# Graph layer on one core: ScalarE builds the last selection matrices, column numbers come in fours, and table work is moved

**Trace summary.** One profiled execution on the slowest core, in us unless ns is written; L12 is line 12 of the kernel. 1 busy time (PEld: TensorE's weight loads), 2 busy tenths in 40 slices (PEclk: granted clock), 3 DMA queues, 4 the chain that ended last, 5 costly groups with the idle time before them and its releaser, 6 DMA issues. The chain is left out here.

```text
span 2704.1 us, 54160 instructions
## 1 busy us (share of the span) xinstructions
PE 2226.7 (82%) x12062; PEld 1745.0 (65%) x12062; DVE 1899.5 (70%) x4557; ACT 1406.1 (52%) x2232; POOL 1676.1 (62%) x1608
## 2 busy tenths in 40 slices
PE   5587677777787888888888888889999999968766
PEld 4465555655565676667676666777777777746545
DVE  7275676877765777777777767777777777746588
ACT  5476455665666455655655555556666665510012
POOL 1447676777777776776766656667777777740000
PEclk9798888999988999999999999999999999989988
DMA  8837685434434666665555666666666666548734
GB/s 276 219 87 226 213 286 165 156 127 154 129 126 130 212 192 206 197 202 186 183 177 168 210 210 200 200 217 199 201 199 194 203 194 200 178 150 231 216 104 131
DMA packets 371577, 503.89 MB, mean 186 GB/s; under 512 B 69201, under 2 KB 295153, under 8 KB 371474
## 3 DMA queue, kind: packets, MB, share of 16 engines
q1 hardware_dynamic: 281474, 277.54, 35.3%
q0 software_dynamic: 76272, 211.67, 23.5%
q10 hardware_dynamic: 13728, 13.67, 1.6%
HBM read 313.34 MB, written 189.37 MB: 186 GB/s over the span
## 5 line engine op out<-in xcount | busy, mean ns | idle before, releaser
L662 POOL DMA_INDIRECT by_node<-work,target x784 | 834.5, 1064 | 376.8 <-issue 218.9
L648 POOL DMA_INDIRECT work<-hn_tab,dst_c x784 | 820.2, 1046 | 273.3 <-issue 227.5
L972 PE MATMUL z3a<-a_p,f_p 128*128 128x512 f32 x1176 | 403.2, 452 | 40.0 <-DVE a_p L1274 39.9
L1274 DVE TENSOR_TENSOR a_p<-stage,a_p 128x512 fp32r<-128x512 f32 x392 | 264.1, 690 | 201.5 <-ACT a_p L775 153.6
L953 PE MATMUL wa<-f_p,a_p 128*128 128x256 f32 x2352 | 388.7, 315 | 0.0
L792 ACT ACTIVATE stage<-z3a,fb_sb 128x512 f32<-128x512 f32 x196 | 134.8, 688 | 455.4 <-PE z3a L972 455.4
L953 PE MATMUL wb<-f_p,a_p 128*128 128x256 f32 x2352 | 354.3, 297 | 0.0
L953 PEld LDWEIGHTS wa<-f_p,a_p 128*128 128x128 f32 x2352 | 340.6, 210 | 11.9 <-issue 2.2
L972 PE MATMUL z3b<-a_p,f_p 128*128 128x512 f32 x1176 | 341.2, 399 | 0.0
L953 PEld LDWEIGHTS wb<-f_p,a_p 128*128 128x128 f32 x2352 | 310.6, 193 | 15.1
L972 PEld LDWEIGHTS z3a<-a_p,f_p 128*128 128x128 f32 x1176 | 225.3, 197 | 142.5 <-issue 65.8
(11 more groups left out here) (194 smaller groups left out, 3928.0 us busy)
## 6 DMA issues: line engine op xcount, KB each, us to landing
x_sb<-by_node SPq DMA_DIRECT2D x264, 528.0 KB
work<-dist SPq DMA_DIRECT2D x196, 128.0 KB
work<-env_d SPq DMA_DIRECT2D x196, 128.0 KB
by_node<-zeros SPq DMA_DIRECT2D x126, 132.0 KB, 3.0
by_node<-zeros SPq DMA_DIRECT2D x8, 1716.0 KB, 18.5
by_node<-zeros SPq DMA_DIRECT2D x4, 3300.0 KB, 28.2
by_node<-zeros SPq DMA_DIRECT2D x49, 264.0 KB
work<-hn_tab,dst_c POOLq DMA_INDIRECT x784
```

Source lines behind the costliest of these rows:

```text
L648: pool.indirect_dma_start(out=hn_g[q][j // 2][:, (j % 2) * HID:(j % 2 + 1) * HID], out_offset=None, in_=hn_tab, in_offset=bass.IndirectOff ...
L662: pool.indirect_dma_start(out=by_node, out_offset=bass.IndirectOffsetOnAxis(ap=target[q][:, j:j + 1], axis=0), in_=mrow[q][:, j, :], in_of ...
L972: i = nc.tensor.matmul(z3[m][:], f2_p[wi][:, kk, m * P:(m + 1) * P], a2_p[c1][ai][:, kk, :], start=kk + term == 0, stop=kk + term == 3)
L1274: V.tensor_tensor(a2_p[k % 2][1][:, m, :], a2[m], a2_p[k % 2][0][:, m, :].bitcast(F32), ALU.subtract).then_inc(done, 1)
```

**Starting point.**

- median of 3 runs: 2694.7 us (2691.38 to 2702.92)
- the profiled execution: 2705.84 us, span 2704.1 us
- granted TensorE clock, mean: 0.942
- busy in the span: PE 82%, DVE 70%, POOL 62%, ACT 52%
- first reading of a column number (sums start): 883.3 us
- last scatter issued, all landed: 2405.1 us, about 2408 us
- first statistics of the second layer norm: 2585.5 us

**Reference program.**

```python
h = relu(layernorm(x))                                   # per node
env = 0.5 * (cos(d * pi / 10) + 1) * (d < 10)            # d = edge_weight
rbf = exp(-0.5 * ((d[:, None] - centers) / (abs(widths) + 1e-5)) ** 2) * env[:, None]
r = silu(rbf @ rbf_w1 + rbf_b1) @ rbf_w2 + rbf_b2
W = silu(silu(r @ filt_w1 + filt_b1) @ filt_w2 + filt_b2) @ filt_w3 + filt_b3
msg = (h[dst] @ node_w + node_b) * W                     # gather, per edge
agg = segment_sum(msg, src, num_segments=6250)           # sum by node
out = layernorm(h + agg) * ln_g + ln_b
return x + out * sigmoid(out @ gate_w + gate_b)
```

**Patch.**

- The last part's blocks are rounded up to one tile, not two: it has 57 quads, not 69. Each tile's sum is added singly to `agg`; before, two tiles were accumulated together and added once.
- In the last part ScalarE builds the picks as relu(1 - (row - column)^2), and six load buffers take the place of three; the first three of the part are loaded as soon as the scatters have landed.
- Four column numbers are loaded by one call, without run-time checks.
- Of the pairs of bulk places, part 2 has 18 in iterations 14 to 16 and 8 in 17 to 20 (before: two in each of 14 to 26), and part 3 two in each of 21 to 33 (before: three in each of 27 to 35).
- Node groups 0 and 1 are normalised singly, the rest in pairs; some set-up work moves between batches, and the first clearing of the table is divided otherwise between SyncE and GpSimd.

```diff
-ALIGN = (P, P, P, 2 * P)
-QUADS = (69, 69, 57, 69)
+ALIGN = (P, P, P, P)
+QUADS = (69, 69, 57, 57)
 RING = 3
+DEEP = 2 * RING
-N_POOL_ZERO = 21
+N_POOL_ZERO = 17
+SP_ZERO = 16
-BULK = {1: (UNROLLED, 3), 2: (HALF_WAY, 2), 3: (FIRST[2], 3)}
+BULK = ((1, UNROLLED, 3, 0, 9), (2, HALF_WAY, 6, 0, 3), (2, PH_IT, 2, 18, 4), (3, PH_IT + 4, 2, 0, 13))
...
+        BATCHES = ((0,), (1,), (2, 3), (4, 5), (6, 7), (8, 9))
...
             landed(N_SUPER)
+            for i in range(RING, DEEP):
+                load(Q_FIRST[3] + i - RING, i)
+            for i in range(RING):
+                sp.wait_ge(seg_ready, 4 * (Q_FIRST[3] - RING + i + 1))
+                load(Q_FIRST[3] + RING + i, i)
...
+            def row_of(m, i, n):
+                slot = (i + RING) % DEEP
+                act.wait_ge(ph_in[slot], 16 * (n + 1 + (IN_LOOP if slot < RING else 0)))
+                act.sem_inc(act_pass, 1)
+                act.activation(row_f[i % 2], ph[slot][:, :, HID].bitcast(I32), ACT.Copy).then_inc(row_ready, 1)
+
+            def last_pick_of(m, i, n, more=True):
+                act.wait_ge(row_ready, m + 1)
+                act.wait_ge(last_pick, m + AHEAD)
+                act.sem_inc(act_pass, 1)
+                for e in range(4):
+                    o = act.activation(off[:, e, :], iota_f[:], ACT.Square, bias=row_f[i % 2][:, e:e + 1], scale=-1.0)
+                o.then_inc(off_ready, 1)
+                if more:
+                    row_of(m + 1, (i + 1) % DEEP, n + (i + 1) // DEEP)
+                act.wait_ge(off_ready, m + 1)
+                act.wait_ge(seg_ready, 4 * m + 4 * (Q_FIRST[3] - RING + 1))
+                act.sem_inc(act_pass, 1)
+                act.activation(pick[i % RING], off, ACT.Relu, bias=1.0, scale=-1.0).then_inc(last_pick, 1)
...
+            def columns_of(q):
+
+                return nc.values_load_multi_w_load_instructions(
+                    win_row[0:1, bass.ds(q * 4, 4)], engines=[mybir.EngineType.DVE], min_val=0, max_val=NB * HID, skip_runtime_bounds_check_because='the table holds no column beyond the spare one')[1]
...
-            def add(tile, bank, half, together=False):
-
-                at = ve.value_load(win_row[0:1, bass.ds(tile, 1)], min_val=0, max_val=NB * HID)
+            def add(tile, at, bank, half):
+
                 node = agg[:, bass.ds(at, HID)]
                 ve.wait_ge(seg_ready, tile - half + 2)
                 ve.wait_ge(add_ready, tile + AHEAD)
-                V.tensor_tensor(node, node, bank[:, half * HID:(half + 1) * HID], ALU.add).then_inc(add_ready, 1 + together)
+                V.tensor_tensor(node, node, bank[:, half * HID:(half + 1) * HID], ALU.add).then_inc(add_ready, 1)
...
+            def last_sums(first, slot):
+                cols = columns_of(first)
+                for e in range(4):
+                    add(first * 4 + e, cols[e], last_bank[(4 * slot + e) // 2 % 6], e % 2)
```

More of the change, by code:

```diff
@@ L71 @@
 N_TILES = 4 * N_QUADS
-SPARE = (N_TILES + 5 * NB) * P
+SPARE = (N_TILES + 4 * NB) * P
 LATER = 16 * FIRST[1]
@@ L197, in build @@
         ph = [x_sb[:, i * 4 * ROW:(i + 1) * 4 * ROW].rearrange("p (t c) -> p t c", t=4) for i in range(RING)]
+        ph += [work[:, i * 4 * ROW:(i + 1) * 4 * ROW].rearrange("p (t c) -> p t c", t=4) for i in range(DEEP - RING)]
+        OFF = 4 * ROW * (DEEP - RING)
+        off = work[:, OFF:OFF + 4 * P].rearrange("p (t n) -> p t n", t=4)
+        row_f = [work[:, OFF + 4 * P + 4 * i:OFF + 4 * P + 4 * i + 4] for i in range(2)]
         def groups(t, first, n=SLOTS, at=0):
@@ L284, in build @@
         bulk_done = sem("bulk_done")
-        ph_in = [sem(f"ph_in{i}") for i in range(RING)]
+        ph_in = [sem(f"ph_in{i}") for i in range(DEEP)]
         pick_ready = sem("pick_ready")
+        last_pick = sem("last_pick")
+        row_ready = sem("row_ready")
+        off_ready = sem("off_ready")
+        act_pass = sem("act_pass")
         seg_ready = sem("seg_ready")
@@ L419, in build @@
         TERMS = ((0, 0), (0, 1), (1, 0))
-        ROUNDS = {g: -(-PAIRS // per) for g, (first, per) in BULK.items()}
-        BULK_END = {g: BULK[g][0] + ROUNDS[g] for g in BULK}
-        PAIRS_BEFORE = {g: sum(ROUNDS[h] * BULK[h][1] for h in range(1, g)) for g in BULK}
+        BATCHES = ((0,), (1,), (2, 3), (4, 5), (6, 7), (8, 9))
+        BATCH_OF = {g: i for i, b in enumerate(BATCHES) for g in b}
+        PAIRS_BEFORE = [sum(per * n for _, _, per, _, n in BULK[:i]) for i in range(len(BULK))]
         TALLIED = (NB, 2 * NB, 3 * NB + 6 * (HALF_WAY - UNROLLED))
@@ L489, in _, with clear_first @@
             sp.wait_ge(zero_fix, 16 * 4)
-            for b in range(N_POOL_ZERO, NB):
-                first = sp.value_load(zero_a[0:1, b:b + 1], min_val=0, max_val=SPARE - P)
-                sp.dma_start(by_node[bass.ds(first, P), :], zeros[:]).then_inc(zero_var, 16)
+            def clear_first(which):
+                for b in which:
+                    first = sp.value_load(zero_a[0:1, b:b + 1], min_val=0, max_val=SPARE - P)
+                    sp.dma_start(by_node[bass.ds(first, P), :], zeros[:]).then_inc(zero_var, 16)
+            clear_first(range(N_POOL_ZERO, N_POOL_ZERO + SP_ZERO))
             def load(q, slot):
@@ L537, in clear_last @@
                     first = sp.value_load(zero_b[0:1, bass.ds(n * 7 + (NB * (g - 1) + i), 1)], min_val=0, max_val=SPARE - ALIGN[g])
[L538 to L542, removed]
+                    sp.dma_start(by_node[bass.ds(first, P), :], zeros[:]).then_inc(later_var[g - 1], 16)
             for s in range(2, 4):
                 distances(s, s % 2)
+            clear_first(range(N_POOL_ZERO + SP_ZERO, NB))
             dst_of(2, 1, 0)
@@ L593, in _ @@
                 sp.dma_start(dst, row(src)).then_inc(bc_in, 16)
[L594 to L600, removed]
+            with sp.Fori(0, QUADS[3] // DEEP - 1) as it:
+                for i in range(DEEP):
+                    sp.wait_ge(seg_ready, it * (4 * DEEP) + 4 * (Q_FIRST[3] + i + 1))
+                    load(it * DEEP + Q_FIRST[3] + DEEP + i, (i + RING) % DEEP)
+            for i in range(QUADS[3] % DEEP):
+                first = QUADS[3] // DEEP * DEEP + i
+                sp.wait_ge(seg_ready, 4 * (Q_FIRST[3] + first - DEEP + 1))
+                load(Q_FIRST[3] + first, (first + RING) % DEEP)
             sp.wait_ge(seg_ready, N_TILES)
@@ L729, in nodes @@
                 if exists(g, N_GROUPS):
-                    act.wait_ge(nrm_ready, g // 2 + 1)
+                    act.wait_ge(nrm_ready, BATCH_OF[g] + 1)
                     for t in range(G_T):
@@ L736, in nodes @@
                 if exists(g - 2, N_GROUPS):
-                    if isinstance(g, int) and g == N_GROUPS + 1:
+                    if isinstance(g, int) and g == N_GROUPS - 1:
                         act.wait_ge(v_small, 8)
@@ L800, in _ @@
             edge_loop(act, step, 1, {UNROLLED: lambda: None})
+            IN_LOOP = Q_FIRST[3] // RING
+            def row_of(m, i, n):
[16 more added lines that the diff above has]
+                act.activation(pick[i % RING], off, ACT.Relu, bias=1.0, scale=-1.0).then_inc(last_pick, 1)
+            act.sem_inc(last_pick, AHEAD)
+            row_of(0, 0, 0)
+            with act.Fori(0, QUADS[3] // DEEP) as it:
+                for i in range(DEEP):
+                    last_pick_of(it * DEEP + i, i, it)
+            for i in range(QUADS[3] % DEEP):
+                last_pick_of(QUADS[3] // DEEP * DEEP + i, i, QUADS[3] // DEEP, i + 1 < QUADS[3] % DEEP)
             def last(g, n, slot):
@@ L890, in nodes @@
                     pe.wait_ge(bias_step, 8)
-                if isinstance(g, int) and g == N_GROUPS - 1:
+                if isinstance(g, int) and g == N_GROUPS - 3:
                     fuse()
@@ L903, in layer1, with sums @@
                 nc.tensor.matmul(z2[0][:], w1_sb[:], r_in[q][:], start=True, stop=True).then_inc(z1_ready, 1)
-            def sums(tile, q, e, slot, bank, new_quad, behind, together=False):
-                if new_quad:
-                    pe.wait_ge(pick_ready, q + 1)
+            def sums(tile, e, slot, bank, behind):
                 if e % 2 == 0:
                     pe.wait_ge(add_ready, tile + (2 - behind + AHEAD))
-                half = 0 if together else e % 2
-                nc.tensor.matmul(bank[:, half * HID:(half + 1) * HID], pick[slot][:, e, :], ph[slot][:, e, 0:HID],
-                                 start=not together or e % 2 == 0, stop=not together or e % 2 == 1).then_inc(seg_ready, 1)
+                nc.tensor.matmul(bank[:, e % 2 * HID:(e % 2 + 1) * HID], pick[slot % RING][:, e, :], ph[slot][:, e, 0:HID],
+                                 start=True, stop=True).then_inc(seg_ready, 1)
             def step(t, n, k, a):
@@ L919, in some_sums @@
                             i, e = (6 * k + j) // 4, (6 * k + j) % 4
-                            sums(tile_of(n, k, j) - e % 2, quad(n, i), e, i % RING, sum_bank[(3 * k + unit) % 2], j == 0 or e == 0, 4)
+                            if j == 0 or e == 0:
```

(92 more changed lines are left out.)

1 line of the change is left out of this document (added).

**After the run.** Faster: a run takes 4.6% less time than it did.

The changed kernel takes 2571.6 us (median of 4 runs, 2569.8 to 2577.5) against 2696.9 us for the kernel before: ratio 0.954, 95% interval 0.951 to 0.957, or 125 us less. The profiled executions differ by 136 us (spans 2704.1 and 2567.9 us), since the one shown of before lay above its median; the table divides these 136 us. An iteration is counted from the start of VectorE's first product in it (the instruction that writes `work<-wa,work`).

What follows compares the result with a forecast made beforehand. VectorE was taken to bound the loop with sums, TensorE the later loop, ScalarE the last part. Savings of 29 + 21 + 38 = 88 us, partly lost to other waits, gave 2615 us, range 2570 to 2665.

Steps and rivals of the forecast that it cites:

- The step on column loads: Loop with sums: adds wait about 57 us on issue over 900 us; one load for four takes away two thirds, 38 us.
- The step on moved places: Loop: 13 pairs fewer from iteration 17 at 3.0 us save 39 us; 12 more in 14 to 16 cost 18; net 21.
- TensorE limits the loop without places: Later loop: TensorE is the limit, 191 of 200 us busy, so no saving was counted there.
- The last part: After the loop: ScalarE becomes the limit, the pace stays about 2.4 us a quad, and 12 fewer quads save 29 us.
- Not counted: Start of the kernel: counted as nothing; the 12 fewer quads were priced only in the last part.

**Why the time fell more than forecast.**

**The main cause.** Before, each of the 24 sums of a loop iteration loaded a column number into a register of VectorE, and a run-time check of its range followed, in VectorE's own instruction stream: a register operation of 190 ns and an assertion of 23 ns behind a load of 307 ns. From iteration 17 to 34, where VectorE has sums, splits, products and bulk places to do, that stream was late. Taking the check away in the kernel before, and nothing else, brought the time from 2706 to 2637 us (ratio 0.973, 0.971 to 0.975), with iterations 17 to 34 at 806 instead of 886 us. From iteration 17 to the last scatter that is 1422.4 instead of 1493.4 us; the whole change has 1422.3 there, so the check alone accounts for all that the loop with sums gained. Putting checked single loads back into the changed kernel undid it completely (1493.6 us, ratio 0.979 against 0.954). Single loads without the check were as good as loads by fours (797.6 against 801.0 us in iterations 17 to 34). So the check is over half of the 125 us, and the "by fours" none of it.

How it costs more than it looks is seen in the order of VectorE's stream (start in us, ns, q for an instruction of the sequencer, line, operation), before:

```
1310.278   694   L1268 TENSOR_TENSOR a_p<-stage,a_p
1310.303    46 q L1259 FUSED_REGOPS
1310.383   315 q L1259 TENSOR_LOAD <-once
1310.732   190 q L1259 FUSED_REGOPS
1310.956    23 q L1259 SEQ_ASSERT
1311.029    40 q L1262 ALU_OP
1311.117    46 q L1263 FUSED_REGOPS
1311.209   420   L1263 TENSOR_TENSOR agg<-agg,cps
```

and in the kernel before without the check:

```
1310.451   691   L1276 TENSOR_TENSOR a_p<-stage,a_p
1310.465    46 q L1259 FUSED_REGOPS
1310.545   316 q L1259 TENSOR_LOAD <-once
1310.911    40 q L1264 ALU_OP
1310.998    46 q L1265 FUSED_REGOPS
1311.091   421   L1265 TENSOR_TENSOR agg<-agg,cps
```

Preparing an add of 0.42 us took 0.91 us of the stream, and 0.63 us without the check. 24 times 0.28 us is 6.7 us an iteration, of which 80 / 18 = 4.4 us were exposed. The page shows VectorE 70% busy, since instructions of the sequencer don't count as busy; the limit was there all the same. The sequencer does run ahead of the engine (the register operation at 1310.465 us began while the instruction of 1310.451 to 1311.142 us was under way), as the Trainium skill says (Perfetto Trace Analysis, "DVE / Act Engine Instruction": it goes on once an instruction lies in the wait queue). But in both listings the register work for an add begins only some 20 ns after the instruction ahead of the add (a split of 0.69 us, at 1310.278 and 1310.451 us). With the check it takes 0.91 us, longer than that split, and VectorE idles 0.24 us; without it 0.63 us, and it doesn't idle. It isn't the total that counts: over iterations 17 to 34 of before, VectorE's sequencer was busy for 373 us and the engine for 651, in 886.

**The step on column loads: right in kind, sized at less than half.** The prediction counted the idle time "until issue" in front of the adds, 57 us over the stretch, and let two thirds of it go: 38 us. Measured: 80 us in iterations 17 to 34 for the check alone, 71 of which remain at the last scatter. It left out the same wait in front of the products (19.7 us of the 700 from 1100 us on; with the adds' 49.6 that is 69.3, or 89 in 900), and it took loading by fours as the saving, where the check was.

**The step on moved places: wrong.** It priced a pair at 3.0 us, from TensorE's 919 instructions in 200 us with places against 1093 without, and counted 39 us for 13 pairs taken out of the loop with sums and 18 us for 12 put into iterations 14 to 16. Put back alone, the old schedule gave ratio 0.955 against 0.954, and the 12 moved pairs cost 0.9 us in their iterations. The 3.0 us were a price that held only while VectorE's stream was late. In the kernel before, iterations with three, two and no pairs took 50.9, 47.7 and 43.3 us (27 to 34, 21 to 26, 37 to 46), so a pair cost 2 to 3 us; with nothing but the check taken out, the same iterations took 45.2, 44.4 and 43.7 us, and a pair cost under 1 us. In the changed kernel with the old schedule a third pair made iterations 27 to 34 2 us longer each (374.1 against 358.3 us), and most of that came back in iterations 35 to 47. What the moved places would give with the check in place stays open: with checked loads put back, the changed kernel has 10 pairs fewer in iterations 17 to 34 and took 890.6 us there, no less than the 886.2 before. Two savings on one engine were added as if each had its full price. What two windows of a trace differ by belongs to all that fills the engine there, not to the one item that comes and goes.

**The limit behind it: GpSimd, not TensorE.** The prediction said that TensorE limits the loop without places. After the change GpSimd issues its indirect transfers without a pause, 1.09 us each and 0.305 us apart; 32 of them are 44.6 us, and an iteration takes 44.5. Iterations 21 to 26 took 266.2 us in the changed kernel, 266.5 with the old places, 266.3 with single loads without the check and 266.6 in the kernel before without the check: the same, however the columns came, as long as they were not checked (with the check 286.1 before, and 302.5 put back into the changed kernel). Before the change GpSimd waited 75.8 us of 600 for VectorE's targets. The trace of before shows the limit already where no places are worked out: from 1800 to 2000 us GpSimd was busy for 154.69 us with 147 instructions, and 154.69 + 147 x 0.305 = 199.5 of 200 us. So the loop could gain little more than the difference to that pace, whatever VectorE was spared.

**The last part: right in size, wrong in limit.** 29 us were forecast for 12 fewer quads at the old pace; 26.5 us were measured, and 12 quads put back alone cost 30.3 us there. The pace stayed at 2.44 us a quad, but not through ScalarE, whose steps repeat every 2.24 us. Four Squares, 1.28 us together, a Relu of 0.63 and a copy of 0.19 are 2.10 us; the forecast had 2.05. On VectorE four adds one behind the other, and a column load, take 2.44 us. With the picks back on VectorE the part took 174.8 us instead of 153.9, so VectorE sets the pace, and ScalarE's picks are worth 21 us beside single adds. That adding each tile singly spent what ScalarE's picks and the six buffers gave is argued from this: ScalarE's picks with two tiles accumulated and added once were not run.

**Not counted: the start and iterations 2 to 5, 17 and 21 us.** Both are clears of HBM rows. The prediction counted nothing for the start, and of the 12 quads it saw the reading and summing, not the clearing. With the old order of SyncE's clears the loop's first product came at 151.4 instead of 132.4 us, since the loads that ScalarE waited for stood behind 28 clears (16 after the change). And with 12 quads more, iterations 2 to 5 took 205.9 instead of 183.1 us, because their rows have to be cleared there, in bursts that fill the DMA engines. These 38 us are the larger part of what the forecast (80 us less) lacked against the 125 us measured.

**How far the total was luck.** The 2571.6 us lie within the stated 2570 to 2665, by 1.6 us, and in part because errors cancelled: 21 us net were counted for moved places that gave nothing measurable, while the column loads gave 33 us more than counted and the clears 38 that weren't counted.

**Iterations 35 to the last scatter, 14 us longer than before.** Most of this is where the line between the stretches falls. They are cut by VectorE's products, and VectorE is further ahead of GpSimd after the change: from the first product of iteration 35 to GpSimd's 561st scatter (16 an iteration) passed 21.2 us before and 30.0 us after, 8.8 us more. By GpSimd's own scatters the rest of the loop took 591.3 us against 586.0, 5.3 us longer. GpSimd had no pause there in either kernel (0.305 us between transfers); its transfers took 1.076 us on the average against 1.059, which is 7 us for 414 of them. **Open:** what lengthened them.

**What to carry to other kernels.**

Count an engine's register instructions as its work: a load of an address, its range check and the arithmetic behind it stand in the same in-order stream as the real instructions, don't show as busy, and can be the limit of an engine that is 70% busy, where more of it than one instruction can hide comes before the next. When two savings fall on the same engine, price them together, and ask which engine is next (add its gaps to its busy time: 469 us busy in 600 was full). When a table shrinks, look also for where it is cleared, and put loads that someone waits for ahead of clears in an in-order queue.

**What the runs showed of the hardware.**

- A load of one register from SBUF took 297 ns at the least and 307 in the median, one of four registers 340 and 345 ns: three more registers cost some 40 ns. The range check of one register added an operation of 190 ns and an assertion of 23 ns to VectorE's stream, 0.28 us with the gaps. The Trainium skill (DMA: Bandwidth & Descriptors, "Latency and other measured facts") gives a floor of about 600 ns for a `tensor_load`; the trace has half of that, and the measurement decides here.
- GpSimd's indirect transfers of 128 rows took 1.01 to 1.11 us each, as means over 600 us, with a gap of 0.305 us between two that no wait explains; 32 of them an iteration make 43 to 45 us.
- ScalarE starts a Square of 128 columns every 0.3 us or so, though each is shown with 390 ns: their ends overlap.
